# Gathered weights' first halves queued behind unit 24, the last gelu ahead of waiting casts, two GpSimd units and the residual product moved

## The chip, the cores and the metric

The kernel runs on all 8 NeuronCores of one Trainium2 chip, in two dies of four cores. Each core computes 4 of the 32 batches with all the weights; the cores exchange nothing. The metric is device time in microseconds of the slowest core.

## The reference

x has 32 batches of 64 tokens of 512 features; a context has 512 rows of 256 features for each batch. Three blocks follow, each added to x:

1. Cross attention: q from the layernorm of x, keys and values from the context, softmax over the 512 rows.
2. A linear attention with 16 heads: queries, keys and values are projected and layernormed, tanh features of queries and keys, one probe query per head that weights the keys by a softmax, a ratio of two products for every query. Its output is layernormed (called o below, `a` in the formula) and goes through an MLP, `h = a + (gelu(a @ W1 + b1) @ W2 + b2)` with 2048 hidden features.
3. A mixture of 8 experts: gate logits, eight Sinkhorn rounds, each expert takes its top 8 tokens of a batch, multiplies them by a 512x512 matrix and scatters them back, scaled by the gate.

All is float32.

## The kernel before, in words

A core has 256 tokens, two tiles (t = 0, 1) of 128. All weight matrices are cut into **units** of 128 x 1024 float32 (512 KB), numbered in the order of use: 0 and 1 are the cross attention's query weights, 2 keys, 3 values, 4 to 13 the linear attention's, 14 to 29 the MLP's (w1 and w2 mixed by `MLP_ORDER`), 30 to 37 the first four experts. The last four experts (the gathered ones) are not units: their first halves go by four transfers into `rows` (L407), whose gains have then been read, and their second halves into stage slots (L411).

TensorE multiplies in a form that needs each float32 split into a high part, rounded, and a low part, the rest: each product is three (high x high, high x low, low x high). So each unit takes four steps:

- SyncE (SP) issues its transfer into one of 8 stage slots (L367), in order of units. Unit u waits until the low half of unit u - 8 is made (`wait_low`). SP is strictly in order, so what is issued ahead of a unit lies ahead of it in the transfers too.
- ScalarE (ACT) casts it: the high half (`highs`, L490), into one of 8 ring slots, when the data has landed and the ring slot is free (`freed_by`).
- VectorE (DVE, `low`, L352) or GpSimd (POOL, `low_part`, L358, in two halves) subtracts to get the low half. `POOL_UNITS` says which unit goes where; units 30 to 37 all go to VectorE.
- TensorE uses it: L1115 for weights held with x moving in w1, L1147 for x held with weights moving.

Each engine runs its own program, written out in order. In the MLP, ScalarE does for each of eight u: two gelus (L658), their cast (L664), then `highs(split_behind(u))`; VectorE the low half of the gelu's result (L983), then `lows(split_behind(u))`. So `split_behind(u)` is the last unit whose halves are made ahead of gelu u + 1. Before, it gives 18, 19, 20, 23, 25, 27, 33, 35 for u = 0 to 7. TensorE does w1's products for u from 0 to 7, with w2's (`down(u, t)`) between them, the last being w1 for u = 7 (which is unit 25), then down(4..7, 0), then down(4, 1), then `raw_transposes(0)`. VectorE's `x2(t)` (L990) adds w2's result of tile t to the residual; x2(0) stands behind `lows(split_behind(7))`. Everything after hangs on it: `raw_transposes(0)` waits for x2(0), and behind it come gate logits, the experts, routing, and the gathered products (L1493) at 176 us.

In the cross attention the softmax's exp (L526) takes a bias that VectorE makes from a maximum (L769), a sum (L770) and a difference (L771), and counts in `abias_ready`. GpSimd also makes every 1/sqrt of the layernorms (`rsqrt`, L430), in order among its units; the one for tile 0 of x1 (the result of the cross attention) stood behind units 1, 2, 3 and 4. TensorE computes the residual x as a product of x with the identity into bank 4 (L1255), to which the attended values are added. VectorE's L786 makes `sel`, a mask product that every bias product on TensorE (`add_bias`) needs.

Of the kernel before, what the change touches and what calls it, by code (L numbers as in the profile page):

```python
# [14 lines left out]
T = TOK // P  # L15
# [15 lines left out]
U_XQ, U_XK, U_XV, U_Q, U_K, U_FQ, U_V, U_FK, U_MLP = 0, 2, 3, 4, 6, 8, 10, 12, 14  # L31
# [7 lines left out]
U_W1 = [U_MLP + MLP_ORDER.index(("w1", u)) for u in range(MLP_UNITS)]  # L39
# [3 lines left out]
U_EXP = U_MLP + 2 * MLP_UNITS  # L43


GATHERED = 4
DENSE = E - GATHERED
U_GATHERED = U_EXP + 2 * DENSE
UNITS = U_EXP + 2 * E
ROUTED = GATHERED * BS  # L50


EXPERT_ORDER = [(0, 0), (1, 0), (0, 1), (1, 1)] + [(e, t) for e in range(2, DENSE) for t in range(T)]

ADD_ORDER = [EXPERT_ORDER.index((e, t)) for e in range(DENSE) for t in range(T)]

# [31 lines left out]
def splittable(done):  # L88
    return max(u for u in range(U_GATHERED) if all(freed_by(v) <= done for v in range(u + 1)))


def split_behind(u):
    if u < 3:
        return U_MLP + 4 + u
    return splittable(U_W1[u]) if u >= 6 else U_MLP + 3 + 2 * u


def build(nc, d, out):
# [11 lines left out]
    with ctx:  # L110
# [15 lines left out]
        res = sb("res", [P, T, D])  # L126
# [44 lines left out]
        g32 = place(W).rearrange("p (s f q) -> p s f q", s=2, f=2)  # L171
        DENSE_PRODUCTS = DENSE * T
        kept = area[:, 0:DENSE_PRODUCTS * D].rearrange("p (n f) -> p n f", n=DENSE_PRODUCTS)
# [82 lines left out]
        def bank(k):  # L256
            return banks[:, k, :]
# [21 lines left out]
        lo_dve, lo_pool = sem("lo_dve"), sem("lo_pool")  # L279
# [14 lines left out]
        sc_mm, abias_ready, probs_ready, rl_ready = (sem(n) for n in ("sc_mm", "abias_ready", "probs_ready", "rl_ready"))  # L294
# [59 lines left out]
        def low_part(eng, u, i):  # L354

            eng.wait_ge(hi_split, u + 1)
            f = slice(i * UNIT // 2, (i + 1) * UNIT // 2)
            return eng.tensor_tensor(half(u, 1)[:, f], stage[:, u % STAGES, f], half(u, 0)[:, f].bitcast(fp32), ALU.subtract)  # L358
# [3 lines left out]
        @block.sync  # L362
        def _(sp):
            def unit(u):
                if u >= STAGES:
                    wait_low(sp, u - STAGES)
                sp.dma_start(stage[:, u % STAGES, :], d["weights"][LAID_OUT.get(u, u)]).then_inc(in_unit[u % STAGES], 16)  # L367

            sp.dma_start(res[:, 0, :], d["x"][0]).then_inc(in_x[0], 16)
            sp.dma_start(res[:, 1, :], d["x"][1]).then_inc(in_x[1], 16)  # L370
            sp.dma_start(cst[:, 0:P], d["consts"][:, 0:P]).then_inc(in_ident, 16)
            unit(0)
            unit(1)
            sp.dma_start(cols[:, :], d["cols"]).then_inc(in_cols, 16)
            unit(2)
            for n in range(CTXT_PARTS):
                part = slice(n * HALF // CTXT_PARTS, (n + 1) * HALF // CTXT_PARTS)
                sp.dma_start(ctxT_all[:, part], d["ctxT"][:, part]).then_inc(in_ctxT[n], 16)  # L378
            unit(3)
            for t in range(T):  # L380
                part = slice(t * HALF // T, (t + 1) * HALF // T)
                sp.dma_start(area[:, part], d["ctx"][:, part]).then_inc(in_ctx[t], 16)
                if t == 0:
                    sp.dma_start(cst[:, P:CONST_WIDTH], d["consts"][:, P:CONST_WIDTH]).then_inc(in_const, 16)
                    sp.wait_ge(xT_mm, T)
                    for q in range(QUADS):
                        sp.dma_start(bias_raw[q * DH:q * DH + 2, :], d["bias"][q]).then_inc(in_bias, 16)
            def row_part(n):
                sp.dma_start(rows[:, 2 * n:2 * n + 2, :], d["rows"][2 * n:2 * n + 2].partition_broadcast(P)).then_inc(in_rows[n], 16)

            for u in range(4, 8):
                unit(u)
                if u == 6:
                    row_part(0)
            unit(8)
            unit(9)
            row_part(1)
            unit(10)
            unit(11)
            row_part(2)  # L400
            for u in range(12, U_GATHERED):
                unit(u)
                if u == U_EXP:
                    for t in range(T):
                        sp.wait_ge(norm_ready["o"], t + 1)
                    for j in range(GATHERED):
                        sp.dma_start(whole(0, j), d["weights"][U_GATHERED + j].rearrange("p (k f) -> p k f", k=2))\  # L407
                            .then_inc(in_gathered[0], 16)
            for j in range(GATHERED):
                wait_low(sp, U_GATHERED + j - STAGES)  # L410
                sp.dma_start(whole(1, j), d["weights"][U_GATHERED + GATHERED + j].rearrange("p (k f) -> p k f", k=2))\  # L411
                    .then_inc(in_gathered[1], 16)
            for n, (t, f, g, bk) in enumerate(SCATTERS):
                sp.wait_ge(x3_ready, n + 1)
                sp.dma_start(out[t][:, f:g], res[:, t, f:g]).then_inc(out_done, 16)
            sp.wait_ge(out_done, 16 * len(SCATTERS))

        @block.gpsimd
        def _(pool):
            count = [0]  # L420

            def edge(ins):

                ins.then_inc(pool_chain, 1)
                count[0] += 1
                return count[0]

            def rsqrt(n, t):
                pool.wait_ge(mv_ready[n], t + 1)
                pool.tensor_tensor(rstd[n][:, t:t + 1], mv[n][:, t, 1:2], minus_half[:, :], ALU.pow)\  # L430
                    .then_inc(rstd_ready[n], 1)

            done = [0]

            def lows(upto):
                for u in range(done[0], upto + 1):
                    if u in POOL_UNITS:
                        low_part(pool, u, 0)
                        low_part(pool, u, 1).then_inc(lo_pool, 1)
                done[0] = upto + 1  # L440

            pool.memset(bn_all[:, :, 6:8], 0.0)
            pool.memset(bn_all[:, :, 8:9], D * LN_EPS).then_inc(eps_set, 1)
            v = edge(pool.memset(minus_half[:, :], -0.5))
            pool.memset(pm[:, :, :, :], 0.0).then_inc(zeroed, 1)
            pool.wait_ge(pool_chain, v)
            for t in range(T):
                rsqrt("x", t)
            lows(4)
            rsqrt("x1", 0)  # L450
            lows(5)
            low_part(pool, 7, 0)
            rsqrt("x1", 1)
            low_part(pool, 7, 1).then_inc(lo_pool, 1)
            done[0] = 8
            rsqrt("q", 0)
            rsqrt("k", 0)
            lows(8)
            rsqrt("q", 1)
            lows(10)  # L460
            rsqrt("k", 1)
            lows(12)
            rsqrt("v", 0)
            lows(15)
            rsqrt("v", 1)
            lows(16)
            for t in range(T):
                rsqrt("o", t)
            for t in range(T):

                pool.wait_ge(norm_ready["o"], t + 1)
                pool.wait_ge(xn_added[t], 1)
                pool.tensor_tensor(res[:, t, :], res[:, t, :], on[:, t, :], ALU.add).then_inc(res_ready, 1)
            pool.wait_ge(pT_mm, T)
            pool.memset(won, 0.0).then_inc(won_zeroed, 1)
            lows(U_EXP - 1)
            for t in range(T):
                rsqrt("y", t)
# [214 lines left out]
        def _(dve):  # L693
# [355 lines left out]
            for t in range(T):  # L1049
                dve.tensor_tensor(won[:, t, :].rearrange("p (e t s) -> p e t s", e=GATHERED, t=T)[:, :, t, :],  # L1050
                                  split(wcode[:, t, DENSE * BS:E * BS], GATHERED),
                                  bc(by_slot[:, t, DENSE:E], 2, [P, GATHERED, BS]), ALU.mult).then_inc(won_ready, 1)
# [24 lines left out]
        def _(pe):  # L1077
            ident = c["ident"]
# [143 lines left out]
            for t in range(T):  # L1222
                for k in range(CC):
                    for bt in range(BPT):
                        b = t * BPT + bt
                        ins = pe.matmul(bank(6 + t)[bt * NQ:(bt + 1) * NQ, :], aT[:, k, b * NQ:(b + 1) * NQ], ctxT[:, k, b, :],
                                        start=(k == 0), stop=(k == CC - 1))
                ins.then_inc(sc_mm, 1)

            def probs_transposes(t):  # L1230
                pe.wait_ge(probs_ready, t + 1)
                transposes(t, lambda k: probs[:, t, k * P:(k + 1) * P], KC).then_inc(pT_mm, 1)
# [18 lines left out]
                    .then_inc(unit_mm if t == T - 1 else tile0_mm, 1)  # L1251


            probs_transposes(0)
            pe.matmul(bank(4), ident, res[:, 0, :], start=True, stop=False)  # L1255
            probs_context(0)
            probs_transposes(1)
            add_bias(bank(4), "x_bv", first=False)
# [221 lines left out]
            for t in range(T):  # L1480
                for k in range(DC):
                    ins = pe.matmul(by_slots[:, k, :, t, :], y[:, t, k * P:(k + 1) * P], split(chosen[:, t, :], GATHERED),
                                    start=True, stop=True)
# [108 lines left out]
```

## Time and profile before

| | us |
|---|---|
| three runs | 188.09, 189.3, 198.92 |
| median | 189.3 |
| profiled execution | 188.82 |
| its span, slowest core (2) | 186.9 |
| spans of all cores | 182.0 to 186.9 |
| TensorE busy (weight loads apart) | 170.8, 91% |
| VectorE busy | 113.5, 61% |
| ScalarE busy | 83.9, 45% |
| GpSimd busy | 55.5, 30% |
| moved by DMA | 31.72 MB, mean 170 GB/s |

Rows of the page and of the timelines are of core 2 unless a group says otherwise. Times run from the first instruction of the core. A row of a timeline merges like instructions: start, duration until the end of the last, engine, line, operation, output <- inputs, form, count; in square brackets the engine's idle time ahead of it and who ended it.

### The profile page before, as it was taken

How to read it: one execution, taken by the hardware profiler on the slowest of the kernel's cores; microseconds unless marked ns; L12 is line 12 of the kernel's file. 1: busy time of each engine (PE TensorE's matmuls, PEld its weight loads, DVE VectorE, ACT ScalarE, POOL GpSimd, SP SyncE). 2: the span in 40 equal slices, each digit the busy share in tenths (PEclk: the TensorE clock that was granted, in tenths of full speed). 3: DMA queues.
4: the chain of work that ended last, by engine and by line, in shares of the span. 5: the costliest groups of instructions: out<-in, count | busy, mean ns of one | idle time of the engine just before them, and what ended most of it. 6: DMA issues, size and time to landing. Idle time of an engine off the chain costs nothing.

```text
span 186.9 us, 2750 instructions; the slowest of 8 cores (182.0 to 186.9 us)
## 1 busy us (share of the span) xinstructions
PE 170.8 (91%) x1022; PEld 134.4 (72%) x1022; DVE 113.5 (61%) x240; ACT 83.9 (45%) x150; POOL 55.5 (30%) x57
## 2 busy tenths in 40 slices
PE   7999959599999998986989999999839999999993
PEld 2589716376889976876969897899628888887641
DVE  1644166388895664675460459985387747557914
ACT  2273336552485815451124999944482412121220
POOL 1246040675264617720060036547001010000000
PEclk9999999999999999995799999988887999999999
DMA  5999999999947244630003074999999000000003
GB/s 128 220 237 307 413 309 317 271 314 359 360 164 217 77 158 121 216 116 0 0 2 112 4 208 138 237 303 316 329 339 361 25 0 0 0 0 4 0 0 112
DMA packets 9101, 31.72 MB, mean 170 GB/s; under 512 B 1144, under 2 KB 1528, under 8 KB 8832
## 3 DMA queue, kind: packets, MB, share of 16 engines
q1 hardware_dynamic: 9088, 31.55, 53.9%
q8 instruction: 8, 0.13, 0.3%
q14 instruction: 5, 0.04, 0.1%
HBM read 31.02 MB, written 0.52 MB: 169 GB/s over the span
## 4 chain that ended last, share of the span: by engine, by line
PE 48%; DMA 19%; DVE 10%; ACT 10%; SPq 5%; issue 4%; POOL 2%; DVEq 0%; ACTq 0%
PE banks L1147 25%; DMA stage<-in_weights 19%; PE banks L1362 6%; ACT ring L490 4%; PE banks L1115 3%; DVE ring L352 3%; ACT area L658 3%; PE banks L1087 2%; PE banks L1493 2%; SPq L378 2%; DVE bn_all L714 1%; POOL ring L358 1%; SPq L367 1%; DVE gT L983 1%; PE banks L1175 1%
## 5 line engine op out<-in xcount | busy, mean ns | idle before, releaser
L358 POOL TENSOR_TENSOR ring<-stage,ring 128x512 fp32r<-128x512 f32 x32 | 44.4, 1411 | 53.0 <-ACT ring L490 53.0
L490 ACT CAST ring<-stage 128x1024 fp32r<-128x1024 f32 x35 | 35.9, 1049 | 4.9 <-DMA stage<-in_weights 4.9
L1147 PE MATMUL banks<-ring,xT 128*128 128x512 f32 x144 | 36.9, 399 | 0.0
L1147 PEld LDWEIGHTS banks<-ring,xT 128*128 128x128 f32 x144 | 26.2, 188 | 6.1 <-issue 1.2
L1147 PE MATMUL banks<-ring,gT 128*128 128x512 f32 x96 | 26.9, 431 | 3.8 <-DVE gT L983 3.6
L352 DVE TENSOR_TENSOR ring<-stage,ring 128x1024 fp32r<-128x1024 f32 x20 | 26.3, 1328 | 3.6 <-ACT ring L490 3.3
L1147 PEld LDWEIGHTS banks<-ring,gT 128*128 128x128 f32 x96 | 19.3, 209 | 9.1 <-DVE gT L983 4.1
L1115 PEld LDWEIGHTS banks<-xT,ring 128*128 128x128 f32 x168 | 21.5, 198 | 0.6
L1115 PE MATMUL banks<-xT,ring 128*128 128x256 f32 x168 | 21.8, 289 | 0.0
L983 DVE TENSOR_TENSOR gT<-area,gT 128x512 fp32r<-128x512 f32 x8 | 8.5, 1061 | 9.2 <-ACT gT L664 9.2
L497 ACT CAST xT<-banks 128x256 fp32r<-128x256 f32 x16 | 5.2, 376 | 17.6 <-PE banks L1087 17.6
L1362 PE MATMUL banks<-ring,xT 128*128 128x256 f32 x72 | 11.1, 313 | 1.1 <-ACT xT L497 1.1
L1362 PEld LDWEIGHTS banks<-ring,xT 128*128 128x128 f32 x72 | 10.1, 213 | 2.1 <-issue 1.9
L681 ACT COPY area<-banks 128x512 f32<-128x512 f32 x7 | 4.1, 589 | 15.3 <-PE banks L1147 15.3
L714 DVE BATCH_NORM_STATS2 bn_all<-banks 128x6 f32<-128x512 f32 x10 | 7.0, 697 | 5.7 <-PE banks L1147 5.6
L1083 PE MATMUL banks<-idle 128*128 128x512 bf16 x29 | 9.0, 471 | 1.2 <-DVE idle L745 1.2
L1115 PE MATMUL banks<-qT,ring 128*128 128x256 f32 x72 | 9.3, 287 | 0.0
L1115 PEld LDWEIGHTS banks<-qT,ring 128*128 128x128 f32 x72 | 8.9, 191 | 0.2 <-issue 0.2
L738 DVE TENSOR_TENSOR xT<-banks,xT 128x256 fp32r<-128x256 f32 x16 | 6.0, 417 | 4.1 <-ACT xT L497 4.1
L658 ACT ACTIVATE area<-banks,cols 128x256 f32<-128x256 f32 x16 | 6.7, 468 | 2.6 <-PE banks L1115 2.6
L1083 PEld LDWEIGHTS banks<-idle 128*128 128x128 bf16 x29 | 3.3, 118 | 5.6 <-issue 3.0
L611 ACT COPY xn<-banks 128x256 f32<-128x256 f32 x6 | 2.2, 372 | 11.2 <-PE banks L1362 11.2
(190 smaller groups left out, 237.1 us busy)
## 6 DMA issues: line engine op xcount, KB each, us to landing
stage<-in_weights SPq DMA_DIRECT2D x42, 512.0 KB, 9.7
area<-in_ctxT SPq DMA_DIRECT2D x4, 512.0 KB, 12.4
area<-in_ctx SPq DMA_DIRECT2D x2, 1024.0 KB, 17.7
rows<-in_weights SPq DMA_DIRECT2D x4, 512.0 KB, 9.7
rows<-in_rows SPq DMA_DIRECT2D x3, 512.0 KB, 22.3
res<-in_x SPq DMA_DIRECT2D x2, 256.0 KB, 3.7
cst<-in_consts SPq DMA_DIRECT2D x1, 469.5 KB, 17.3
out<-res SPq DMA_DIRECT2D x1, 256.0 KB, 2.1
```

Of the source, the lines that this page charges most:

```text
L352: return eng.tensor_tensor(half(u, 1), stage[:, u % STAGES, :], half(u, 0).bitcast(fp32), ALU.subtract)
L358: return eng.tensor_tensor(half(u, 1)[:, f], stage[:, u % STAGES, f], half(u, 0)[:, f].bitcast(fp32), ALU.subtract)
L490: act.copy(half(u, 0), stage[:, u % STAGES, :]).then_inc(hi_split, 1)
L497: act.copy(dst[:, 0, 2 * i:2 * i + 2, tile_cols(t)], split(bank(bk), DC)[:, 2 * i:2 * i + 2, :])\
L658: ins = act.activation(g32[:, u % 2, o, :], bank(H1_BANKS[u % 4])[:, o * TOK:(o + 1) * TOK], ACT.Gelu, bias=b1c[:, f:f + 1])
L714: after(edge(dve.bn_stats(bn[n][:, t, 0:6], ap)))
L738: dve.tensor_tensor(dst[:, 1, 2 * i:2 * i + 2, tile_cols(t)], split(bank(bk), DC)[:, 2 * i:2 * i + 2, :], dst[:, 0, 2 * i:2 * i + 2, tile_ ...
L983: dve.tensor_tensor(gT[:, u % G_SLOTS, 1], g32[:, u % 2], gT[:, u % G_SLOTS, 0].bitcast(fp32), ALU.subtract)\
L1083: pe.matmul(bank(bk), idle[:, 0:P], idle[:, :], start=True, stop=True)
L1115: ins = pe.matmul(outs[o], half(u, w)[:, at:at + P], x[:, l, k, :], start=(done[o] == 0), stop=(done[o] == len(PARTS) * DC - 1))
L1147: ins = pe.matmul(out_, x(l, k), half(u, w)[:, k * D:(k + 1) * D], start=(first and k == 0 and n == 0), stop=(last and k == 1 and n == len ...
L1362: ins = pe.matmul(bank(EARLY_BANK[u, t])[:, 0:256], xT[:, l, k, tile_cols(t)], half(U_W1[u], w)[:, k * 256:(k + 1) * 256], start=((w, l) = ...
```

## The change

- The gathered experts' first halves are issued behind unit `FIRST_GATHERED` = `U_MLP + 10` = 24, no longer behind unit 30 (`U_EXP`). The waits ahead of them are the same.
- `split_behind(6)` becomes 29 (was 33): ahead of the last gelu (u = 7) ScalarE casts up to unit 29 only, and VectorE makes low halves up to 29. `split_behind(7)` is 35 as before, so units 30 to 33 are cast and subtracted behind gelu 7.
- GpSimd makes unit 3's low half only when both biases of the softmax are there, and does the rsqrt of x1's tile 0 between the two halves of unit 4.
- The residual's product with the identity stands ahead of `probs_transposes(0)` on TensorE, no longer behind it.

```diff
+FIRST_GATHERED = U_MLP + 10
...
-    return splittable(U_W1[u]) if u >= 6 else U_MLP + 3 + 2 * u
+    return splittable(U_W1[u]) if u >= 7 else U_MLP + 3 + 2 * u
...
             for u in range(12, U_GATHERED):
                 unit(u)
-                if u == U_EXP:
+                if u == FIRST_GATHERED:
                     for t in range(T):
                         sp.wait_ge(norm_ready["o"], t + 1)
...
             for t in range(T):
                 rsqrt("x", t)
-            lows(4)
+            lows(2)
+            pool.wait_ge(abias_ready, T)
+            lows(3)
+            low_part(pool, 4, 0)
             rsqrt("x1", 0)
+            low_part(pool, 4, 1).then_inc(lo_pool, 1)
+            done[0] = 5
             lows(5)
...
+            pe.matmul(bank(4), ident, res[:, 0, :], start=True, stop=False)
             probs_transposes(0)
-            pe.matmul(bank(4), ident, res[:, 0, :], start=True, stop=False)
             probs_context(0)
```

## Rows read from the trace of the kernel before

**Rows 1.** The cores: span and mean granted TensorE clock

```profile
core 2: 186.9 us, clock 0.957
core 5: 183.9 us, clock 0.955
core 6: 186.7 us, clock 0.948
```

**Rows 2.** The page's 40 slices of 4.67 us: granted clock and DMA, in tenths

```profile
PEclk9999999999999999995799999988887999999999
DMA  5999999999947244630003074999999000000003
```

**Rows 3.** The chain of waits: start us, us, what

```profile
120.87 14.42 DMA stage<-in_weights
```

**Rows 4.** Timeline of ScalarE, gelu 6 to gelu 7

```profile
123.86 0.84 ACT L658 ACTIVATE area<-banks,cols 128x256 f32<-128x256 f32 x2 [2.44 <-PE banks L1115]
...
131.55 1.05 ACT L490 CAST kT<-stage 128x1024 fp32r<-128x1024 f32 x1 [3.35 <-DMA stage<-in_weights]
...
136.27 0.83 ACT L658 ACTIVATE area<-banks,cols 128x256 f32<-128x256 f32 x2
```

**Rows 5.** Timeline of TensorE; then a window (busy PE, PEld, DVE, ACT, POOL; clock, DMA)

```profile
126.81 3.38 PE L1115 MATMUL banks<-xT,ring 128*128 128x256 f32 x24
...
138.53 4.61 PE L1147 MATMUL banks<-ring,gT 128*128 128x512 f32 x12 [3.62 <-DVE gT L983]
...
139.00:142.40 3.40, 3.40 (x10) 2.63 (x9) 3.15 (x4) 0.64 (x1) 0.00 (x0) 0.52 0.98 335
```

**Rows 6.** Timeline of VectorE: a low half behind gelu 6, two behind gelu 7, x2(0)

```profile
126.34 1.23 DVE L352 TENSOR_TENSOR ring<-stage,ring 128x1024 fp32r<-128x1024 f32 x1 [0.26 <-ACT ring L490]
...
138.73 2.36 DVE L352 TENSOR_TENSOR ring<-stage,ring 128x1024 fp32r<-128x1024 f32 x2 [0.26 <-ACT ring L490]
141.30 0.69 DVE L990 TENSOR_TENSOR res<-banks,res 128x512 f32<-128x512 f32 x1 [0.21 <-issue]
```

**Rows 7.** Timeline of SP, the gathered first halves

```profile
116.24 2.28 SPq L407 DMA_DIRECT2D rows<-in_weights  x4
```

**Rows 8.** Timelines of cores 5 (two rows) and 6 (three): last w1 product to x2(0)

```profile
126.94 3.38 PE L1115 MATMUL banks<-xT,ring 128*128 128x256 f32 x24
...
139.06 0.69 DVE L990 TENSOR_TENSOR res<-banks,res 128x512 f32<-128x512 f32 x1
...
127.76 2.97 PE L1115 MATMUL banks<-xT,ring 128*128 128x256 f32 x21
...
138.30 4.24 PE L1147 MATMUL banks<-ring,gT 128*128 128x512 f32 x12 [2.84 <-DVE gT L983]
...
140.78 0.69 DVE L990 TENSOR_TENSOR res<-banks,res 128x512 f32<-128x512 f32 x1
```

**Rows 9.** Timeline of the cross attention in core 2

```profile
24.50 1.18 DVE L771 TENSOR_TENSOR abias<-s,amax 128x1 f32<-128x1 f32 x1
...
26.55 0.66 PE L1087 MATMUL banks<-cst,probs 128*128 128x128 f32 x4 [1.90 <-ACT probs L526]
...
36.17 0.55 POOL L430 TENSOR_TENSOR rstd_x<-mv_x,minus_half 128x1 f32<-128x1 f32 x1
```

**Rows 10.** Timeline of the cross attention in core 5

```profile
26.46 0.66 PE L1087 MATMUL banks<-cst,probs 128*128 128x128 f32 x4 [0.33 <-ACT probs L526]
...
26.95 1.02 PE L1255 MATMUL banks<-res,cst 128*128 128x512 f32 x2
27.11 0.16 DVE L771 TENSOR_TENSOR abias<-s,amax 128x1 f32<-128x1 f32 x1
...
28.90 0.69 DVE L786 TENSOR_TENSOR sel<-cst,sign 128x512 fp32r<-128x512 f32 x1
...
32.52 2.56 POOL L358 TENSOR_TENSOR ring<-stage,ring 128x512 fp32r<-128x512 f32 x2 [7.18 <-ACT ring L490]
...
32.73 1.15 DVE L798 TENSOR_TENSOR zero_key<-phi,cst 128x16 f32<-128x16 f32 x1
```

## The prediction

> **What bounds the kernel.** I read the cores first [rows 1]: core 2 ends the execution at 186.9 us and core 6 follows at 186.7, with core 5 three microseconds ahead. The profiled execution took 188.82 us, so 1.9 us lie around the span. It stands 0.5 us under the shown median of 189.3, whose three runs go from 188.09 to 198.92, and I make the sum against it.
>
> Then the page's slices [rows 2]. The reader is to see two things. Counted from 1, the DMA engines are full in slices 26 to 31 (117 to 145 us) and empty in slices 19 to 21 (84 to 98 us). And the granted TensorE clock is down at three places: slices 19 and 20 (the chain into the attention norm), 27 to 30, and slice 31.
>
> Then the chain of waits [rows 3]: its one long piece of DMA is the transfer of a stage slot from 120.87 us on, 14.4 us. The ScalarE rows [rows 4] say which. Gelu 6 runs at 123.86. The casts of units 30 to 33 stand behind it in ScalarE's order and ahead of gelu 7. The cast of unit 31 waits 3.35 us for its data, those of 32 and 33 wait too, and gelu 7 only starts at 136.27. Its input was there long before: the last w1 product (24 matmuls of L1115) ends at 126.81 + 3.38 = 130.19 [rows 5]. TensorE does the down products that it can, then sits idle 3.62 us until gelu 7's low half at 138.5, and its next 12 matmuls take 4.61 us, because the clock of 139.0 to 142.4 is 0.52, that is 1.2 GHz after a long idle. The four gathered transfers are issued from 116.24 to 118.5 [rows 7], behind unit 30 and ahead of unit 31, so all of 31 to 37 queue behind 2 MB that the kernel reads at 176 us.
>
> **The change, part by part.**
>
> *Gathered halves.* FIRST_GATHERED is 24, so they are issued behind unit 24, once both tiles of the attention output are normed, in the stretch where DMA is empty [rows 2]. SP's own 2.3 us for four issues [rows 7] delay little: unit 25, queued behind them on SP, waits for the low half of 17, which VectorE makes only after the transposes and the halves of the same norm. Unit 25 lands a few us later, well ahead of its cast behind gelu 4: hidden. The full stretch of six slices, 28 us, carries units 29 to 37 and the eight gathered halves, 17 transfers of 512 KB, or 1.65 us each; four fewer ahead of them let units 31 to 35 land 6.6 us sooner. Removed: the DMA waits of casts 31 to 33.
>
> *Gelu 7 ahead of casts 30 to 33.* split_behind(6) goes from 33 to 29. ScalarE reaches gelu 7 at 127.3 and runs it when w1's last product is there: 130.2 instead of 136.3, 6.1 us earlier. TensorE's 3.6 us of idle disappear there. But what is late next? The casts of 30 to 35 and their low halves now all stand behind gelu 7, on both engines, and VectorE's x2(0) stands behind low half 35. This is the step that decides. From gelu 6 to the first low half behind it are 126.34 - 123.86 = 2.48 us [rows 4, 6]. VectorE makes two low halves in a row in 2.36 us, so 1.13 from start to start and 1.23 for the last [rows 6]; ScalarE's casts are a little quicker and the data has landed. So x2(0) comes 2.48 + 5 x 1.13 + 1.23 = 9.4 us after gelu 7 starts.
> Core 2: 130.2 + 9.4 = 139.6, before 141.30 [rows 6], a gain of 1.7.
> Core 6: 127.76 + 2.97 + 9.4 = 140.1, before 140.78 [rows 8], a gain of 0.7.
> Core 5: 126.94 + 3.38 + 9.4 = 139.7, before 139.06 [rows 8], a loss of 0.6.
> So the change levels the cores: those that had waited for data gain, those that had not lose, because two low halves after gelu 7 have become six.
>
> *From x2(0) to the end.* TensorE falls idle at 138.53 - 3.62 = 134.9 in core 2 after 18 products in 4.7 us [rows 5]; with gelu 7 there, 12 more (down(7,0), down(4,1)) take it to 138.0. Then it waits for x2(0), written at 139.6 + 0.7 = 140.3, and everything after hangs on that. Core 5, whose clock stayed up, needs 183.9 - 139.06 = 44.8 us; core 2 needs 45.6 and core 6 45.9, the fall of the clock being inside [rows 1, 6, 8]. With 44.8 for all: core 2 184.4, core 6 184.9, core 5 184.5.
>
> *GpSimd's unit 3.* It now waits for both biases of the cross attention's softmax. In core 2 VectorE's last tiny subtraction took 1.18 us beside unit 3's low half [rows 9], and core 5's 0.16 [rows 10]; this goes, worth 1.0 us to core 2's exp, nothing to core 5's. In exchange GpSimd's 2.56 us for a unit [rows 10] start at 27.3 in core 5, behind the second bias, and end at 29.8, over the product sel (L786, 28.90 [rows 10]). Bounds for that: nothing, if it slips past, and 0.9, if it is held until GpSimd is through. The nearest row is a two-source SBUF product beside GpSimd's low half of unit 4: 1.15 us for 16 columns, ending with GpSimd's instruction [rows 10]. I take 0.5. By the Trainium skill, "SBUF — State Buffer", Who interferes with whom, a VectorE instruction with two SBUF inputs is held for the whole of a GpSimd instruction that reads SBUF and was issued first; by that the full distance counts, 0.5 to 0.9 here, without it the edit would cost nothing. The 1.15 us row agrees.
>
> *The residual product ahead of the transposes.* It takes 1.02 us [rows 10]. Before, it lay beside ScalarE's copy of the transposed probabilities, and I count 0.1 of it as exposed, an estimate. Now it fills TensorE's idle time ahead of the transposes: 1.90 us in core 2 [rows 9], which is enough; 0.33 us in core 5 [rows 10], which is not: 0.95 - 0.33 = 0.6 late, less the 0.1, gives 0.5. Bounds: -0.1 and +0.6.
>
> *GpSimd's unit 4 around rsqrt.* In core 2 the rsqrt for tile 0 of x1 starts at 36.17 [rows 9], when unit 4 is through; after the change it needs only half of unit 4. Worth up to that half, 1.3, in core 2, at most 0.1 in core 5, whose statistics came as GpSimd ended. Unit 4's second half then ends 1.3 us after the rsqrt, still ahead of q's projection; unit 12's transfer waits for it, in a stretch where 20 us of transfers are queued ahead of the casts.
>
> Early sum: core 5 +0.5 + 0.5 - 0.1 = +0.9 (between -0.2 and +1.5), core 6 about +0.5, core 2 -0.5, an estimate, since its tile 1 then meets GpSimd's unit 7, whose data comes when it comes. TensorE is busy nearly throughout from 46 to 134 us, so I let these shifts run through.
>
> **Sum.** Core 5: 184.5 + 0.9 = 185.4. Core 6: 184.9 + 0.5 = 185.4. Core 2: 183.9. The slowest is 185.4, which is 1.5 under 186.9; with 1.9 around it 187.3 us. That is 0.8% less than the profiled execution and 1.1% less than the median; about 2% is what a measurement of this kernel can tell from no change.
>
> **Rivals.**
> *The clock falls again.* TensorE now idles 140.3 - 138.0 = 2.3 us ahead of x2(0), in every core by the same sum, so eight cores run the risk that two had. For it: core 6's clock fell after only 2.84 us of idle [rows 8]. Against it: it is less than both cases seen. The price is core 2's excess of 0.8 up to half of the 3.4 us of [rows 5] at half clock, 1.7, all on the path now: 188.1 to 189.0 us. "TensorE: Matmul & The Clock Gate" of the Trainium skill (Part 1, What's actually happening) says that idling halves this clock; by that rule alone every core is at risk.
> *DMA lightens and the clock with it.* The clock is 0.8 in slices 27 to 30 [rows 2], where DMA is full too. If the first were due to the second and left out the 8.7 us from 121.5 up to w1's last product, these would be 0.2 x 8.7 = 1.7 us shorter: 185.6, and under 185.5 if the stretch behind gains as well. Against: slices 2 to 11 have DMA as full with the clock up [rows 2].
> *The early edits cost nothing and core 6 sets the end:* 184.9 + 1.9 = 186.8, near the forecast.
> *Slower.* One mechanism: the half clock holds for twice as long, as in slices 19 and 20 [rows 2] (about 7 us with much of it at 1.2 GHz), starting at x2(0) in core 5 or 6. Seven us at half clock cost 3.5 on the path: 185.4 + 3.5 + 1.9 = 190.8. It decides as soon as the idle stretch is followed by work as thin as there, and gate logits and transposes are thin. Against: the fall in slice 31 was half as long.
> *The change does not do what it says:* unit 31 to 35 could still land late, with eight cores reading at once. Unit 35's cast now comes 2.4 + 5 x 1.0 = 7.4 us after gelu 7, at about 136.6, and it would have to land after that, as late as today; then the time stays near 188.8.
>
> **Chances.** The forecast with its neighbour without early cost 0.50; clock falls once 0.22; lighter DMA 0.14; still late data 0.06; long half clock 0.08. The range takes in the lighter DMA and the single fall with its bounds: 185.2 to 189.6, and leaves out the long half clock and the far end of the lighter DMA. Over 2% faster than the median is under 185.5: the greater part of the lighter DMA, 0.10. Over 2% slower is 191.9 and more even against the fastest run: the long half clock with the early cost at its upper bound and the least bit more, 0.05. Within 2% 0.85.
>
> **What would show it.** Right: gelu 7 within 0.1 us of w1's end, no DMA wait ahead of casts 31 to 35, six low halves in a row on VectorE between gelu 7 and x2(0), x2(0) 9.4 us behind gelu 7, the spans of the cores closer together; the gathered rows landing by 104 us; sel ending later against exp than before. Wrong: x2(0) following gelu 7 by much less, a clock of 0.5 anywhere between 138 and 150 us, or a clock above 0.8 between 122 and 137.

## The result, and the profile after

The changed kernel takes 188.29 us in the median of 20 runs, beside 188.70 for the kernel before on the same chips: a ratio of 0.9945, with a 95% interval of 0.9921 to 0.9969. That is a gain of half a per cent, inside the 2% that a measurement of this kernel tells from no change, and inside the range of 185.2 to 189.6. The profiled execution took 188.35 us, with a span of 186.6 in core 3. In some executions of several kernels here two or more cores show a mean clock near 0.84 and the time is some per cent longer; the medians take these in, the ratios and intervals leave them out.

The cores come first again. Four rows of the changed kernel, span and mean granted clock:

```profile
core 2: 182.9 us, clock 0.972
core 3: 186.6 us, clock 0.962
...
core 5: 184.8 us, clock 0.970
...
core 7: 186.1 us, clock 0.963
```

Cores 3 and 7 end over a microsecond behind all others, and have the lowest clock. Core 2, which had been last [rows 1], is now first. The slices of the page, of core 3, answer to [rows 2]:

```profile
PEclk9999699999999999998599999999996999999999
DMA  5999999999936361641007833869786000000003
```

DMA works in slices 22 and 23 (7 and 8 tenths, 3 and 0 before), where the four gathered transfers now go, and is at 9 in one of the slices 26 to 31 instead of in all six. The clock has no 0.8 in slices 27 to 30. It is down in slice 5, in 19 and 20, and in slice 31. The timeline of core 3 shows what leads to the last of these. First ScalarE (start, duration until the end of the last, engine, line, operation, output <- input, form, count, idle time ahead):

```profile
131.09 0.84 ACT L664 ACTIVATE area<-banks,cols 128x256 f32<-128x256 f32 x2 [2.23 <-PE banks L1121]
131.96 0.62 ACT L670 CAST gT<-area 128x512 fp32r<-128x512 f32 x1
132.48 1.04 ACT L496 CAST qT<-stage 128x1024 fp32r<-128x1024 f32 x1
133.43 1.05 ACT L496 CAST kT<-stage 128x1024 fp32r<-128x1024 f32 x1
134.38 3.89 ACT L496 CAST ring<-stage 128x1024 fp32r<-128x1024 f32 x4
```

Gelu 7 starts with w1's last product, and the six casts (units 30 to 35) run without a gap, where [rows 4] had a DMA wait of 3.35 us and gelu 7 at 136.27. VectorE of the same core:

```profile
132.61 0.69 DVE L989 TENSOR_TENSOR gT<-area,gT 128x512 fp32r<-128x512 f32 x1 [3.44 <-ACT gT L670]
133.56 1.23 DVE L353 TENSOR_TENSOR qT<-stage,qT 128x1024 fp32r<-128x1024 f32 x1 [0.26 <-ACT qT L496]
134.70 1.22 DVE L353 TENSOR_TENSOR kT<-stage,kT 128x1024 fp32r<-128x1024 f32 x1
135.84 4.62 DVE L353 TENSOR_TENSOR ring<-stage,ring 128x1024 fp32r<-128x1024 f32 x4
140.38 0.68 DVE L996 TENSOR_TENSOR res<-banks,res 128x512 f32<-128x512 f32 x1
```

Six low halves in a row, then x2(0) (L996) at 140.38: 9.3 us behind gelu 7, in this core and in all others. The reader should look at the first bracket too: VectorE is idle for 3.44 us just ahead of this row of low halves. TensorE of the same core, and two windows (us; busy PE, PEld, DVE, ACT, POOL; granted clock, DMA share, GB/s):

```profile
128.01 3.04 PE L1121 MATMUL banks<-xT,ring 128*128 128x256 f32 x24
130.88 6.99 PE L1153 MATMUL banks<-ring,gT 128*128 128x512 f32 x30
141.12 0.81 PE L1093 MATMUL banks<-cst,res 128*128 128x128 f32 x4 [3.25 <-DVE res L996]
```

```profile
121.00:131.00 10.00, 10.00 (x68) 9.24 (x67) 7.52 (x6) 5.59 (x8) 5.22 (x4) 1.00 0.84 277
...
141.50:144.90 3.40, 3.40 (x13) 2.82 (x11) 2.46 (x5) 1.85 (x3) 0.55 (x1) 0.50 0.37 151
```

The idle time that had stood ahead of down(7, 0) [rows 5] stands behind down(4, 1) now, 3.25 us waiting for x2(0), and the clock is at 1.2 GHz for the 3.4 us that follow. This is so on all 8 cores (idle 3.2 to 3.3 us); in core 7 the clock stays there for 10.2 us. Core 3 is last because it had also lost time early: 3.4 us at a clock of 0.50 from 18.6 us on, with TensorE busy throughout and only 0.88 us idle a little ahead. The same 24 products of the cross attention, in core 3 and in core 4:

```profile
17.85 4.61 PE L1121 MATMUL banks<-qT,ring 128*128 128x256 f32 x24
17.46 3.12 PE L1121 MATMUL banks<-qT,ring 128*128 128x256 f32 x24
```

That is 1.5 us, and core 3 had already begun them 0.4 us behind core 4. At its first exp (26.38 us) it is 1.9 us or more behind every other core, and from there it takes 104.7 us to the end of w1, where cores 1, 4, 5 and 6 take 104.6 to 104.7. Its w1 ends at 131.05 us, that of the other cores between 127.6 and 129.1.

### The profile page after: what moved, and what is told of

The parts are those of the page before. It is cut to its first block, busy times and chain, and to the rows that moved or that the text cites. A ratio compares the mean times of both kernels' runs of the same rounds, so it can differ in the third digit from the quotient of the medians.

```text
span 186.6 us, 2751 instructions; the slowest of 8 cores (182.9 to 186.6 us)
## 1 busy us (share of the span) xinstructions
PE 170.7 (91%) x1022; PEld 135.0 (72%) x1022; DVE 114.6 (61%) x240; ACT 83.6 (45%) x150; POOL 55.5 (30%) x57
## 4 chain that ended last, share of the span: by engine, by line
PE 63%; DVE 13%; ACT 9%; DMA 5%; issue 4%; POOL 2%; SPq 1%; DVEq 0%; ACTq 0%
PE banks L1153 28%; PE banks L1121 10%; PE banks L1368 6%; DMA stage<-in_weights 5%; DVE ring L353 4%; ACT ring L496 3%; PE banks L1093 3%; PE banks L1499 2%; PE banks L1232 2%; ACT area L664 2%; DVE bn_all L720 1%; POOL ring L359 1%; PE banks L1132 1%; PE banks L1422 1%; PE banks L1245 1%
## 5 line engine op out<-in xcount | busy, mean ns | idle before, releaser
L353 DVE TENSOR_TENSOR ring<-stage,ring 128x1024 fp32r<-128x1024 f32 x20 | 27.1, 1377 | 1.3 <-ACT ring L496 1.0
L1153 PE MATMUL banks<-ring,gT 128*128 128x512 f32 x96 | 25.2, 412 | 0.2
L1153 PEld LDWEIGHTS banks<-ring,gT 128*128 128x128 f32 x96 | 18.2, 197 | 4.7 <-POOL ring L359 0.6
L1121 PEld LDWEIGHTS banks<-xT,ring 128*128 128x128 f32 x168 | 20.9, 191 | 0.5
L1121 PE MATMUL banks<-xT,ring 128*128 128x256 f32 x168 | 21.3, 284 | 0.0
L1368 PE MATMUL banks<-ring,xT 128*128 128x256 f32 x72 | 11.5, 319 | 1.1 <-ACT xT L503 1.1
L1121 PE MATMUL banks<-qT,ring 128*128 128x256 f32 x72 | 10.8, 317 | 0.0
L1121 PEld LDWEIGHTS banks<-qT,ring 128*128 128x128 f32 x72 | 10.4, 222 | 0.2 <-issue 0.2
## 6 DMA issues: line engine op xcount, KB each, us to landing
area<-in_ctxT SPq DMA_DIRECT2D x4, 512.0 KB, 11.5
```

Of the source, the lines that this page charges most:

```text
L353: return eng.tensor_tensor(half(u, 1), stage[:, u % STAGES, :], half(u, 0).bitcast(fp32), ALU.subtract)
L1121: ins = pe.matmul(outs[o], half(u, w)[:, at:at + P], x[:, l, k, :], start=(done[o] == 0), stop=(done[o] == len(PARTS) * DC - 1))
L1153: ins = pe.matmul(out_, x(l, k), half(u, w)[:, k * D:(k + 1) * D], start=(first and k == 0 and n == 0), stop=(last and k == 1 and n == len ...
L1368: ins = pe.matmul(bank(EARLY_BANK[u, t])[:, 0:256], xT[:, l, k, tile_cols(t)], half(U_W1[u], w)[:, k * 256:(k + 1) * 256], start=((w, l) = ...
```

## The experiments

My theory after these rows: the early transfers bring the gain; `split_behind(6)` = 29 gives most of it back, since six low halves stand between gelu 7 and x2(0) and the wait lowers the clock; the two early edits are worth little. The main rival: gelu 7 had to be moved for the gain to come, and something else, early or in DMA, holds the time.

**One part at a time.** Four kernels on one chip, the kernel before at 188.44 us there. `e1` moves the gathered transfers and nothing else:

```diff
+FIRST_GATHERED = U_MLP + 10
...
-                if u == U_EXP:
+                if u == FIRST_GATHERED:
```

> Only the gathered first halves move (behind unit 24); split_behind, GpSimd's order and the residual product are as before. Theory A (the split behind gelu 6 costs what the early transfers give): casts 30 to 33 find their data, gelu 7 starts some 1 to 2 us behind w1's last product, only two low halves stand behind it, so x2(0) comes 5.5 to 6.5 us after w1's last product, where the changed kernel has 9.3; TensorE idles under 1 us there, its clock does not fall near 138 us, and the slowest span is 181 to 183.5 us, the ratio to before 0.970 to 0.985. Theory B (the gelu ahead of the casts is what gains, the transfers alone give little): casts 31 to 33 still wait, gelu 7 starts 3 us or more behind w1's last product, ratio 0.995 to 1.005. On the clock from 121 to 137 us: if the full DMA stretch was the cause of the 0.81, it is gone here too; if the order of the casts was, it stays.

`e2` has the new split alone:

```diff
-    return splittable(U_W1[u]) if u >= 6 else U_MLP + 3 + 2 * u
+    return splittable(U_W1[u]) if u >= 7 else U_MLP + 3 + 2 * u
```

> Only split_behind(6) becomes 29. Theory A: gelu 7 runs at once behind w1's last product, but casts 31 to 35 wait for transfers behind the 2 MB, and six low halves stand ahead of x2(0): x2(0) 9.3 us or more behind w1's last product, at 139 to 141 us as before; ratio 0.995 to 1.01. Theory B: ratio 0.985 to 0.995. The clock from 121 to 137 us stays 0.81 if full DMA is its cause.

`e3` has the two early edits alone (GpSimd's order and the place of the residual product, as in the diff of the change).

> Only GpSimd's units 3 and 4 and the residual product move. By my sum most cores reach gelu 0 0.5 to 0.9 us later, since the product waits on TensorE and sel and its mask sign wait for GpSimd: ratio 1.000 to 1.006. The rival is that the early edits cost nothing or help (exp sooner): ratio 0.995 to 1.000. The clock from 121 to 137 us stays 0.81.

`e4` is the changed kernel with the line of `split_behind` as before (33).

> The changed kernel with split_behind(6) back at 33, everything else as changed. Theory A: as with the gathered transfers alone, x2(0) 5.5 to 6.5 us behind w1's last product, no fall of the clock near 138 us, slowest span 181 to 184 us, 2 to 4 us less than the changed kernel; if the early edits cost, up to 0.5 us above the kernel with the gathered transfers alone. Theory B: slower than the changed kernel.

| kernel | median us | ratio | 95% interval |
|---|---|---|---|
| e1, transfers only | 183.14 | 0.9719 | 0.9663 to 0.9775 |
| e2, split only | 191.03 | 1.0099 | 1.0061 to 1.0137 |
| e3, early edits only | 189.35 | 1.0039 | 1.0012 to 1.0066 |
| e4, all but the split | 184.62 | 0.9787 | 0.9704 to 0.9869 |

Four transfers moved are worth 2.8%, more than the whole change. The slowest core of `e1`, core 6, in the timelines of ScalarE, VectorE and TensorE:

```profile
128.54 1.99 ACT L491 CAST ring<-stage 128x1024 fp32r<-128x1024 f32 x2
130.44 0.82 ACT L659 ACTIVATE area<-banks,cols 128x256 f32<-128x256 f32 x2
...
127.72 1.56 DVE L353 TENSOR_TENSOR qT<-stage,qT 128x1024 fp32r<-128x1024 f32 x1 [0.67 <-ACT qT L491]
129.21 2.31 DVE L353 TENSOR_TENSOR kT<-stage,kT 128x1024 fp32r<-128x1024 f32 x1
131.45 2.35 DVE L353 TENSOR_TENSOR ring<-stage,ring 128x1024 fp32r<-128x1024 f32 x2
133.72 0.68 DVE L984 TENSOR_TENSOR gT<-area,gT 128x512 fp32r<-128x512 f32 x1
134.32 2.35 DVE L353 TENSOR_TENSOR ring<-stage,ring 128x1024 fp32r<-128x1024 f32 x2
136.59 0.68 DVE L991 TENSOR_TENSOR res<-banks,res 128x512 f32<-128x512 f32 x1
...
134.45 3.01 PE L1148 MATMUL banks<-ring,gT 128*128 128x512 f32 x12 [1.42 <-DVE gT L984]
```

With the data there in time, the casts of 30 to 33 cost gelu 7 only 1.5 us (130.44, where w1 ends at 128.93; the same 1.5 us on all 8 cores). VectorE has started on them at 127.72, before w1 is through, and works without a gap up to x2(0), 7.7 us behind w1's end. The two low halves that stand behind gelu 7 cost 2.3 us; in the changed kernel the six cost 6.8 us, after an idle 3.44 us in which `e1` makes one of them and more than half of a second. TensorE idles 1.42 us, and no core of `e1` has its clock below full speed between 108 and 150 us. I had expected x2(0) 5.5 to 6.5 us behind w1's end; the excess is mostly the low half of 2.31 us, while GpSimd works on a unit from 126.81 to 130.44.

`e2` shows the other half. Its gelu 7 is on time, and its x2(0) comes 9.3 us behind w1's end in one core and 9.5 to 11.5 in the others, since their units 34 and 35 land late again. VectorE and TensorE of its core 0:

```profile
137.88 2.46 DVE L352 TENSOR_TENSOR ring<-stage,ring 128x1024 fp32r<-128x1024 f32 x2 [1.98 <-ACT ring L490]
...
140.99 1.12 PE L1087 MATMUL banks<-cst,res 128*128 128x128 f32 x4 [5.41 <-DVE res L990]
```

TensorE idles 3.2 to 5.4 us, and the clock falls on all 8 cores, for 10.2 us in five of them. In `e3` gelu 7 waits for data as before. In `e4`, with its clock up at this place, x2(0) comes 7.7 us behind w1's end, as in `e1`.

**What the clock costs, and what the low halves cost.** Both kernels start from the changed one, and the chip's kernel before is at 189.42 us. `e5` keeps TensorE busy ahead of x2(0) with 13 products nobody reads:

```diff
                 if n == 1:
+                    keep_clock(13)
                     raw_transposes(0)
```

> The changed kernel with 13 matmuls of the idle tile (bf16, 512 columns, result unused) on TensorE between down(4,1) and the wait for x2(0), about 2.8 us of work in the 3.2 us in which it idles. If the fall of the clock behind that idle is a cost on the path: no clock of 0.5 near 138 us, x2(0) to the end 44.7 to 44.9 us in place of 46.2, ratio to before 0.985 to 0.990 (changed kernel 0.9945). Rival: the fall is hidden beside VectorE, then x2(0) to the end stays at 46 and the ratio at 0.993 to 0.997. x2(0) itself stays 9.3 us behind w1's last product.

Measured: 185.28 us, 0.9773 [0.9753, 0.9792]. TensorE and VectorE of its core 2:

```profile
129.07 6.99 PE L1153 MATMUL banks<-ring,gT 128*128 128x512 f32 x30
136.13 2.75 PE L1089 MATMUL banks<-idle 128*128 128x512 bf16 x12
139.31 0.66 PE L1093 MATMUL banks<-cst,res 128*128 128x128 f32 x4 [0.42 <-DVE res L996]
...
138.57 0.68 DVE L996 TENSOR_TENSOR res<-banks,res 128x512 f32<-128x512 f32 x1
```

x2(0) comes 9.3 us behind gelu 7, as in the changed kernel, but the products behind it run at full clock: from x2(0) to the end it is 183.2 - 138.57 = 44.6 us, against 46.2 in core 3 of the changed kernel. Over the cores it is 44.6 to 44.8 us against 46.0 to 46.3 in the seven where the fall is short, so a short fall costs about 1.5 us. The median falls by more, 1.7% of 189.4 us or 3.3 us; part of that is the long fall that some core draws, as core 7 did (186.1 - 137.1 = 49.0 us from x2(0) to the end).

`e6` leaves the clock to itself and puts the low halves of 34 and 35 behind x2(0):

```diff
-                lows(split_behind(u))
+                lows(min(split_behind(u), U_EXP + 3))
```

> The changed kernel, but VectorE makes the low halves of units 34 and 35 behind x2(0), with 36, and not ahead of it. If the row of low halves sets x2(0): it comes 7.0 to 7.2 us behind w1's last product (four low halves in place of six), TensorE idles about 1 us there and its clock stays up, ratio 0.975 to 0.984. Rival (TensorE's down products or the cast of 35 set it): x2(0) stays at 9 us, ratio 0.993 to 0.997. A third way: x2(0) is sooner but x2(1), now behind 34 to 36, comes over 7.5 us after it and gives 1 to 2 us back.

Measured: 184.41 us, 0.9717 [0.9698, 0.9737]. VectorE and TensorE of its core 0:

```profile
134.33 2.35 DVE L353 TENSOR_TENSOR ring<-stage,ring 128x1024 fp32r<-128x1024 f32 x2
136.60 0.68 DVE L996 TENSOR_TENSOR res<-banks,res 128x512 f32<-128x512 f32 x1
...
139.56 3.49 DVE L353 TENSOR_TENSOR ring<-stage,ring 128x1024 fp32r<-128x1024 f32 x3
...
137.34 0.65 PE L1093 MATMUL banks<-cst,res 128*128 128x128 f32 x4 [0.98 <-DVE res L996]
```

x2(0) is 7.1 us behind w1's end, the idle time is 0.98 us, and the clock stays up. Not all of the 2.3 us is gained: four low halves, three of them in a row, now stand between x2(0) and x2(1), which follows by 8.3 us, against 6.8 in `e5`, where only two stand there.

**Does gelu 7 matter at all?** On the same chip, `e7` is `e1` with gelu 7 ahead of two of the casts rather than behind all four:

```diff
+    if u == 6:
+        return U_EXP + 1
```

> The gathered transfers moved as in the change, the early edits not made, and split_behind(6) = 31, between before's 33 and the change's 29. Casts 30 and 31 just fill ScalarE until w1's last product; gelu 7 runs within 0.2 us of it, TensorE's 1.4 us of idle ahead of down(7,0) are gone, four low halves stand behind gelu 7, x2(0) 7.1 us behind w1's last product (7.7 with split 33, 9.3 with 29). Ratio 0.966 to 0.971, some 0.3% under the gathered transfers alone. Rival: down(4,1) and the four low halves are about as late, no gain, 0.970 to 0.974.

Measured: 184.31 us, 0.9728 [0.9708, 0.9747], the same as `e1`. In its core 1 gelu 7 starts 0.04 us behind w1's last product, and x2(0) 7.67 us behind it; the idle 1.57 us stand ahead of the transposes and no longer ahead of down(7, 0). So between 31 and 33 the split decides nothing: VectorE has the same work between w1's end and x2(0), in another order. `e8` takes the low halves of 34 and 35 off that work as well (the edits of `e6` and `e7`, on `e1`).

> As the kernel with split 31, and low halves 34 and 35 behind x2(0). x2(0) is then set by down(7,0), about 5.6 us behind w1's last product, and TensorE goes into the transposes without idling: 1.5 to 2 us more, ratio 0.957 to 0.964. Rival: x2(1), behind low halves 34 to 37 on VectorE, comes over 7.8 us after x2(0) and gives most back: 0.965 to 0.972.

Measured: 182.78 us, 0.9649 [0.9633, 0.9665]. VectorE of its core 4, where w1 ends at 129.18:

```profile
132.29 2.35 DVE L355 TENSOR_TENSOR ring<-stage,ring 128x1024 fp32r<-128x1024 f32 x2
134.74 0.69 DVE L993 TENSOR_TENSOR res<-banks,res 128x512 f32<-128x512 f32 x1
```

x2(0) comes 5.6 us behind w1's end, TensorE runs from the down products into the transposes without idling, and the time follows. This beats both kernels, by 3.5% and about 3%.

**The two early edits apart, on `e1`'s base.** Here the kernel before is at 189.26 us. `e9` has GpSimd's edit beside the early transfers, `e10` the residual product's.

> The gathered transfers and GpSimd's units 3 and 4, without the residual product and the split. The kernel with gathered and both early edits was 184.62 us, with gathered alone 183.14. If the wait for GpSimd (sign and sel) is the costly half: gelu 0 comes 0.4 us or more later in most cores than with gathered alone against exp 0, ratio to before 0.975 to 0.980. If the residual product is: ratio 0.970 to 0.974, as gathered alone.

> The gathered transfers and the residual product ahead of the transposes, without GpSimd's edit and the split. If the product is the costly half (up to 0.6 us where TensorE idles only 0.3 us ahead of the transposes, nothing where it idles over 1 us): ratio 0.974 to 0.979. If GpSimd's edit is: 0.970 to 0.974.

Measured: 0.9717 [0.9672, 0.9763] and 0.9718 [0.9667, 0.9768], each the same as `e1`. (In the profile of `e10` cores 4 and 5 have a clock of 0.81 from 41 us on, and I read only the stretch ahead of it.) The times don't tell the edits apart, but the rows of the cross attention do. I took, from every profile, the cores that had no low clock in this stretch, and for each kind of kernel the median of its cores:

| early part | cores | exp 0 starts | from there to the norm of x1's tile 0 | norm starts |
|---|---|---|---|---|
| as before | 50 | 24.93 | 9.99 | 35.06 |
| GpSimd's edit | 8 | 23.96 | 10.97 | 34.94 |
| residual product's edit | 8 | 25.09 | 9.99 | 35.20 |
| both | 39 | 24.16 | 10.96 | 35.12 |

GpSimd's edit gives 0.8 to 1.0 us at exp 0 (0.7 of it counted from VectorE's first maximum) and takes 1.0 back behind it; the residual product adds nothing to the way from exp 0 to the norm. At the norm the early part is worth 0.1 us either way. What takes the 1.0 back, in the changed kernel's core 1 (VectorE, then GpSimd):

```profile
27.35 0.87 DVE L791 TENSOR_SCALAR sign<-cst 128x128 f32<-128x128 f32 x1
28.25 0.69 DVE L792 TENSOR_TENSOR sel<-cst,sign 128x512 fp32r<-128x512 f32 x1
...
25.64 2.50 POOL L359 TENSOR_TENSOR ring<-stage,ring 128x512 fp32r<-128x512 f32 x2 [8.52 <-DVE abias L777]
```

and the same instruction in core 1 of `e1`, where GpSimd has nothing to do at that time:

```profile
27.29 0.33 DVE L786 TENSOR_SCALAR sign<-cst 128x128 f32<-128x128 f32 x1
```

The sign ahead of `sel` is held until GpSimd's unit 3 is through (28.22, against 28.14), and `sel` itself then takes its usual 0.69 us. In core 4 of `e9` the sign takes 1.39 us. In the medians of the four rows of the table it takes 0.33, 1.38, 0.33 and 0.87 us. It is shorter with both edits than with GpSimd's alone because it starts later: exp 1 follows exp 0 by 2.51 us instead of 2.01. So beside GpSimd's edit the residual product does cost 0.5 us, but only time in which the sign would have been held, and `sel` ends 5.0 us behind exp 0 in both cases (4.0 without GpSimd's edit). By the Trainium skill, "SBUF — State Buffer", Who interferes with whom, a tensor_scalar can take both ports of VectorE and so be held by GpSimd although it has one SBUF input; the rows agree.

**A version further.** `e11` is `e8` with the late low halves moved to GpSimd, which has nothing to do there: units 35 to 37 join `POOL_UNITS`.

```diff
+            rsqrt("y", 0)
+            lows(36)
+            rsqrt("y", 1)
+            lows(37)
```

> Gathered transfers moved, split_behind(6) = 31, VectorE's x2(0) behind low half 33, then low half 34, and units 35 to 37 on GpSimd, which is idle from 131 us on: 35 and 36 between the two rsqrt of y, 37 behind them. If x2(1) came 8.3 us behind x2(0) in the kernel with split 31 and x2 sooner because VectorE had four low halves in between: now 6.9 to 7.2 us, ratio 0.955 to 0.960. Rival: GpSimd, reading two SBUF inputs, holds VectorE's own SBUF work (x2's statistics and norm, gate values) or its second rsqrt comes late behind unit 36: x2(1) at 8 us or more or raw transposes of tile 1 later, ratio 0.963 to 0.968.

Measured: 182.46 us, 0.9650 [0.9595, 0.9705], no faster than `e8` by this interval. VectorE of its core 4:

```profile
137.29 1.51 DVE L724 TENSOR_SCALAR area<-res,mv_y,rstd_y 128x512 f32<-128x512 f32 x1 [0.66 <-POOL rstd_y L433]
138.72 1.25 DVE L999 TENSOR_SCALAR mean_part<-gate_sum,mv_y,rstd_y 128x8 f32<-128x8 f32 x1
...
142.30 0.69 DVE L995 TENSOR_TENSOR res<-banks,res 128x512 f32<-128x512 f32 x1 [0.40 <-PE banks L1152]
```

x2(1) follows x2(0) by 7.3 us instead of 8.3, as meant, but the norm's two TENSOR_SCALAR take 1.51 and 1.25 us, where they took 0.55 and 0.29 in `e8`: 1.9 us of holds for a gain of one. Behind x2(1) the norm of tile 1 is held too (1.48 us in this core), and from x2(0) to the end it is 45.4 to 45.6 us, against 45.7 to 46.0 in `e8`: of the gain some 0.3 us are left.

**Was the clock of 0.81 the kernel's?** The slices before showed it on every core from 121 us on [rows 2], and it is in my sum. `e12` is the kernel before once more, for its profile.

> The kernel before, unchanged. Its first profile had a granted clock of 0.81 from 121 to 137 us on all cores, and none of the kernels with one part of the change had it. If that stretch belongs to the kernel before it is there again; if it varies between executions it is gone, w1's last product ends at 127.5 to 129.5 us, gelu 7 still waits until 132 us or later, and TensorE idles over 4 us ahead of down(7,0), with its clock falling behind that in most cores.

It took 190.27 us in the profiled execution, with core 5 the slowest at 188.4 us. Two of its windows, and its TensorE:

```profile
121.60:130.20 8.60, 8.60 (x61) 8.03 (x60) 7.28 (x6) 5.56 (x8) 4.81 (x4) 1.00 0.98 296
138.00:144.80 6.80, 5.76 (x15) 4.50 (x16) 5.19 (x8) 2.25 (x3) 0.55 (x1) 0.50 1.01 357
```

```profile
139.04 5.49 PE L1147 MATMUL banks<-ring,gT 128*128 128x512 f32 x12 [4.28 <-DVE gT L983]
```

DMA is as full, and the clock is 1.00. None of the 8 cores shows 0.81, nor does any core of `e2` and `e3`, which have the same full stretch. Instead all 8 fall to 1.2 GHz for 3.4 to 6.8 us from 134 to 138 us on, during or behind 3.6 to 4.7 us of idle time. So in the first profile of before TensorE was slower up to w1's end and idled less, 1.4 to 3.6 us, and two cores fell; that the one brought the other is likely, not shown. What brought the 0.81 in that execution is open. It is not tied to this kernel: it stands in cores 4 and 5 of `e10` for nearly all of the time from 41 us on, while cores 6 and 7 of the same die show no 0.81.

## Why the prediction was right, and where it was not

The number stands one microsecond beside the forecast and in the range, and the verdict is the likeliest one. That it is so near is in part luck, as the sum below shows. The case that came was not the forecast. It was the rival "the clock falls again", with a chance of 0.22 and 188.1 to 189.0 us.

- *Gathered halves.* The mechanism was right: units 31 to 35 land at 125.9 to 132.6 us in core 3, ahead of their casts at 133.4 to 138.3. The last gathered row came at 106.7 there, not by 104, which cost nothing. What the step did not do was price this part alone. It had "removed: the DMA waits of casts 31 to 33" in it, and those waits were most of the reason why gelu 7 was late: it came 3.9 to 6.1 us behind w1's end before, and 1.5 in `e1` with its place unchanged.
- *Gelu 7 and x2(0).* "x2(0) comes 9.4 us after gelu 7 starts": measured 9.3, on 8 of 8 cores, and gelu 7 0.04 us behind w1's end. This term was right to a tenth. Its meaning was not drawn: I compared it with the cores before (gains of 1.7 and 0.7, a loss of 0.6) and called it levelling. Against the split as before with the same transfers it is a loss in every core, 9.3 against 7.7 us, and with the clock it makes 0.9945 out of 0.9787.
- *From x2(0) to the end.* "With 44.8 for all": measured 46.2 in core 3. This is the step that failed. The 2.3 us of idle time were the difference of an end of VectorE's work and an end of TensorE's, and the second was timed from rows in which the clock was 0.81: 18 products in 4.7 us, and 12 more reckoned from them at 3.1. At full clock the 30 took 6.99 us, so TensorE was done 6.8 us behind w1's end instead of 7.8, and idled 3.25 us. The argument "it is less than both cases seen" had nothing under it any more. Nor did the two cases bound the risk: core 0 of the same profile idled 3.06 us at this place, longer than core 6, and kept its clock. The rival's price, 0.8 to 1.7 us, holds the 1.4 measured, and `e5`, which removes the fall, gives 44.6 to 44.8, as core 5 of before had it (44.8).
- *The clock of 0.81.* I took it as staying, with the early edits' sum through to w1's end. It was absent on all cores, and w1 ended at 127.6 to 129.1 us in seven of them. Only a part of that is the clock: from gelu 0 to w1's end it was 26.9 to 27.2 us before (103.22 to 130.19 in core 2) and 26.0 in every core of the changed kernel, so the 0.81 was worth 0.8 to 1.1 us; the rest lies ahead of gelu 0. The rival "DMA lightens and the clock with it", which had 1.7 us for it, would have given this absence a cause; `e12`, with its clock at 1.00 under DMA of 0.98, shows that full DMA alone does not bring the 0.81. Core 3, at 131.05, reached the 131.2 of my sum for core 6 by another way, its early 3.4 us at half clock. So it is by luck that the number fits: two misses stand against each other, a tail 1.4 us too short and a w1 too late in seven cores, and a third event that I had not foreseen, core 3's early fall, brought the slowest core near the forecast.
- *Sum for core 3:* 131.05 + 0.04 + 9.3 + 46.2 = 186.6, and 1.75 around it.
- *Early edits.* For core 5 the sum was +0.9, of which 0.5 for `sel`. Held was the instruction ahead of it, the sign, by 0.5 us in core 1. That GpSimd held a tiny instruction of the bias was not core 2's affair alone before, but that of the median core, so 0.8 came back. The residual product, for which I had 0.5, cost its 0.5 at exp 1, but hidden under the hold of the sign: the two terms do not add. The sum is +0.1 in the medians above. `e3`'s 0.4% is more than that and is not explained by the norm; it stays open.
- *Slower.* The half clock that holds for longer was there, in core 7 (10.2 us), at 49.0 us from x2(0) to the end. It did not set the time since it hit a core that had reached x2(0) 3.3 us before core 3. In `e2`, where five cores had it, the time was 191.03 us, near the 190.8 of that rival, though in another kernel, with late data as well.
- *"The spans of the cores closer together"*: 182.0 to 186.9 before, 182.9 to 186.6 after, hardly. What levels w1's end to x2(0) does nothing for what differs ahead and behind.

Still open: where the 0.81 comes from, why the same 3.25 us of idle time is followed by 3.4 us at half clock in seven cores and by 10.2 in one, whether `e11` is a little better than `e8`, and why `e3` is 0.4% slower than before.

## What to carry to other kernels

Where a change has several parts, write the sum for each part alone too: here a transfer moved out of a full stretch into an empty one was worth 2.8%, and the reordering that came with it made up for a wait that was then gone. When work is moved behind a critical instruction, look at what the engine does in the time it leaves: VectorE idled 3.4 us and then had six low halves ahead of the instruction that everything waits for. An idle stretch worked out as a difference of two engines must be worked out at the clock that the engine will have, and a second profile of the same kernel shows which stretches of low clock come again.

## What the runs showed of the hardware

- TensorE's clock and idle time: 0.98, 1.42 and 1.57 us never brought it down on any core of `e1`, `e4`, `e6` and `e7` near 138 us; 2.6 us in `e3` did not in core 4, and 2.7 us did in core 1; 3.2 us and more did in all cores of the changed kernel, `e2` and `e12`. The idle time alone does not decide: core 0 of the first profile of before kept its clock at 3.06 us, while core 2 of `e2` fell at 38.2 us behind 2.4 us, core 5 of `e12` at 35.6 us during 2.3 us, and core 3 of the changed kernel at 18.6 us with 0.88 us of idle time 1.6 us before it. The length of the fall varies between cores with the same idle time, 3.4 to 10.2 us.
- A granted clock of 0.81 for 15 to 18 us on all cores at once, in the first profile of before, is absent in the second one and in all the others at that place but for cores 4 and 5 of `e10`, which have 0.81 for most of the execution. It made the way from gelu 0 to w1's end 0.8 to 1.1 us longer, out of 26.0.
- GpSimd's half units hold one-input TENSOR_SCALARs of VectorE: 0.33 to 0.87 and 1.39 us, 0.55 to 1.51, 0.29 to 1.25. An addition with one input in the banks, x2(1) of `e11`, took its 0.69 us beside them.
